# Attention's first batch worked in halves, its loads issued in the expert stage before it, and that stage's clears moved

## The chip, the cores and the metric

One core of a Trainium2 chip runs the whole program. The metric is the device time in microseconds (us) of one execution.

## The reference, cut to what matters

```python
x = x + 0.5 * ffn(layernorm(x), gate_w, w1, w2)     # 16 experts, 2 per token, capacity 1280
x = x + attn(layernorm(x), W_qkv, b_qkv)            # causal, one head of width 256
x = x + 0.5 * ffn(layernorm(x), gate_w, w1, w2)
```

x is 8 x 1024 x 256 in float32. In `ffn` each token goes to two of 16 experts (256 -> 512 -> 256 with an exact GELU), each expert takes at most 1280 picks, and the two results come back with their weights. The layer norms are per token over 256 values.

## The kernel before, in words

The program is a row of blocks, and all engines meet at the end of each: constants; `route_phase` (first routing); `expert_phase` "m1" (first experts); `attention_phase` "at"; `expert_phase` "m2" (second experts). Semaphores order the work inside a block, and each engine runs its instructions in the order in which they are written. DMAs are issued by two engines: SP issues the plain ones, all on one queue; POOL (GpSimd) issues the indirect ones (gathers and scatters) and has small arithmetic between them.

**m1** works through 8 pairs of experts (`body(i)`, the last with `i is end`), 10 groups of 256 rows to a pair (`j` from 0 to 9, `GPE` = 5 groups to an expert). For each group TensorE transposes the gathered rows, multiplies up, and multiplies down; ACT and DVE split each operand into a high and a low float32r part; ACT copies the result to one of five buffers `m_yo`. On SP's queue stand, per group, `store(i, j)` (L827, the result to `y1`; a store waits for ACT's copy), and per pair two weight loads of 1 MB each at j = 0 and j = 5 (L810, L811) and two `clear` calls (L821) at j = 2 and j = 7. A clear writes 1440 KB of empty rows to `rows`, which the *second* routing fills during attention; no one in m1 reads them. At the end of m1 SP waits for its last stores (L849) and its clears (L850), and then the engines meet (L802 in the trace, the block's end).

**at** works through 8 batches of 1024 tokens, which are 8 tiles of 128 rows. Of the first batch, before `bodies`, this has to be done:

- SP: `load_xa(0)` (L1241, x into `at_xa`, in halves of 512 KB), `at_raw_w` (L1269, 768 KB), two biases (L1271, L1272), then the stores of x1 and the loads of the next batch, each behind a wait.
- POOL: 16 gathers of expert results into eight buffers `at_yb` (`gather_y(0, 0)`, `gather_y(0, 1)`, L1306), then `scale(0)`, which is `norm_factors` (L182 to L189: four small instructions, a power among them at L184), then `bias(0, 0)` (L1296) and the first eight gathers of batch 1.
- DVE: for each pair of tiles `combine` (L1570: x plus weighted gathers) and `norm_stats` (L1580), then `norm_mean_var(0)` (L1589) over all eight tiles, then the preparation of the attention weights (L1694 to L1699: scale, high part, low part), then `low_x` (L1596) and `low_qk` (L1605).
- ACT: `norm` (L1479), `high_x` (L1487), `high_qk` (L1497).
- PE: `turn_x(0)` (L1359: four units of four 128x128 transposes into banks 0 to 3), then `qk(0)` (L1367: eight units of six matmuls of 512 columns, into bank `u % 4`). Units 0 to 3 use the first 512 tokens (tiles 0 to 3), units 4 to 7 the second 512. Then `v(0)`, which waits for the last `low_qk`.

In the later batches this same work is spread inside the body of the batch before, so only the first batch's stands alone.

Of the kernel before, what the change touches and what calls it, by code (L numbers as in the profile page):

```python
# [26 lines left out]
P = 128  # L27
# [59 lines left out]


def setup_constants(nc, ctx, s, gate_wT):

# [27 lines left out]
    s.raw2_0 = sb("raw2_0", [P, FC, D], F32)  # L118
    s.preloaded = ctx.enter_context(nc.semaphore("preloaded"))
    s.psum = ctx.enter_context(nc.psum_tensor("psum", [P, 8 * BANK], F32))  # L120

# [55 lines left out]

def norm_factors(pool, s, mv, vareps, rstd, shift, sem, c):

    n = c * NORM_STEPS  # L180
    stand_alone(pool, s)
    pool.tensor_scalar(vareps[:], mv[:, :, 1], EPS, None, ALU.add).then_inc(sem, 1)  # L182
# [3 lines left out]
    pool.tensor_tensor(vareps[:], mv[:, :, 0], rstd[:], ALU.mult).then_inc(sem, 1)  # L186
    pool.wait_ge(sem, n + 3)
    stand_alone(pool, s)
    pool.tensor_scalar(shift[:], vareps[:], -1.0, None, ALU.mult).then_inc(sem, 1)  # L189


class Router:
# [143 lines left out]
    def pool_scale(self, pool, c):  # L336

        pool.wait_ge(self.meanvar, c + 1)
        norm_factors(pool, self.s, self.mv, self.vareps, self.rstd, self.shift, self.scaled, c)

# [394 lines left out]
def expert_phase(nc, s, name, rows, stream=None):  # L735
# [6 lines left out]
    with ExitStack() as ctx:  # L742
# [59 lines left out]
        with nc.Block() as block:  # L802
            @block.sync
            def _(sp):
# [319 lines left out]
def attention_phase(nc, s, name):  # L1124
# [6 lines left out]
    with ExitStack() as ctx:  # L1131
# [6 lines left out]
        r = Router(nc, ctx, s, f"{name}_route", s.out, s.rows, banks=[7], last_banks=list(range(7)))  # L1138
        xa = sb("xa", [P, TPC, D], F32)
        xan = sb("xan", [P, TPC, D], F32)  # L1140
# [9 lines left out]
        wl = sb("wl", [P, DC, 3 * D], F32R)  # L1150
        bqk = sb("bqk", [P, 2 * DC], F32)
        bv = sb("bv", [P, D], F32)
        qkh = sb("qkh", [P, 2 * DC, SEQ], F32R)
# [10 lines left out]
        x2 = r.xc  # L1164
        raw_w = sb("raw_w", [P, DC, 3 * D], F32)
        w_in = sem("w_in")
        w_ok = sem("w_ok")
        xa_in = [sem(f"xa_in{h}") for h in range(2)]
        y_in = [sem(f"y_in{q}") for q in range(NYB // 2)]
# [59 lines left out]
        def routed(b):  # L1229
            return b > 0  # L1230

        with nc.Block() as block:
            @block.sync
            def _(sp):
# [49 lines left out]
            def _(pool):  # L1286
                def scale(b):

                    pool.wait_ge(meanvar, b + 1)
                    norm_factors(pool, s, mv, vareps, rstd, shift, scaled, b)  # L1290

# [38 lines left out]
                gather_y(0, 1)  # L1330
                scale(0)
                pool.wait_ge(w_in, 16 * 3)
# [15 lines left out]
            def _(pe):  # L1348
                def turn_x(b, units=range(XT)):

                    for u in units:
                        pe.wait_ge(normed, b * TPC + 2 * u + 2)

                        if not (isinstance(b, int) and b == 0):
                            pe.wait_ge(exped, b * TPC - (1 if u < 2 else 0))
                        out = bank[u]
# [105 lines left out]

                turn_x(0)
                pe.wait_ge(w_ok, 3)
                qk(0)
                bodies(pe, body)
# [6 lines left out]
            def _(act):  # L1473
                def norm(b, tiles):
                    if 0 in tiles:
                        act.wait_ge(scaled, b * NORM_STEPS + NORM_STEPS)
                        after(act, x_turned, b * XT)
# [4 lines left out]
                def high_x(b, units=range(XT)):  # L1482
                    if 0 in units:
                        after(act, projected, b * PROJ)
                    for u in units:
                        act.wait_ge(x_turned, b * XT + u + 1)
                        act.activation(xTh[:, :, 2 * u * P:(2 * u + 2) * P],  # L1487
                                       bank[u].rearrange("p (d t) -> p d t", d=DC),
                                       ACT.Copy).then_inc(x_hi, 1)

                def high_qk(b):
                    after(act, scored, b * TPC)
                    for u in range(PROJ_QK):
                        m, t = u % (2 * DC), u // (2 * DC)
# [65 lines left out]
            def _(dve):  # L1560
# [16 lines left out]
                def norm_stats(b, tiles):  # L1577
                    for j in tiles:
                        dve.wait_ge(combined, b * (TPC // 2) + j // 2 + 1)
                        last = dve.bn_stats(stats[:, j, :], xa[:, j, :])  # L1580
                    if TPC - 1 in tiles:
                        last.then_inc(stat, 1)

                def norm_mean_var(b):
                    dve.wait_ge(stat, b + 1)
                    after(dve, normed, b * TPC)
                    stand_alone(dve, s)
                    for j in range(TPC):
                        last = dve.bn_aggr(mv[:, j, :], stats[:, j, :])  # L1589
                    last.then_inc(meanvar, 1)  # L1590

                def low_x(b, units=range(XT)):
                    for u in units:
                        dve.wait_ge(x_hi, b * XT + u + 1)
                        cols = slice(2 * u * P, (2 * u + 2) * P)
                        dve.tensor_tensor(xTl[:, :, cols],  # L1596
                                          bank[u].rearrange("p (d t) -> p d t", d=DC),
                                          xTh[:, :, cols].bitcast(F32), ALU.subtract).then_inc(x_lo, 1)
# [145 lines left out]
```

## Time and profile before

| | |
|---|---|
| median of 3 runs | 1662.36 us (1660.89 to 1668.02) |
| profiled execution, its own time | 1665.55 us |
| its span, first to last instruction | 1663.8 us |
| mean granted TensorE clock | 0.928 of full speed |
| busy share of the span: PE, DVE, ACT, POOL | 88%, 66%, 42%, 50% |
| DMA over the span | 233.33 MB, 140 GB/s |

The span has four stretches: routing to about 168 us, m1 to 622.6, attention to 1207, m2 to the end. Busy shares are shares of one engine's time; the granted clock is a share of TensorE's full 2.4 GHz, so 0.50 is its lower level of 1.2 GHz. Times in rows are counted from the span's first instruction.

### The profile page before, as it was taken

What the parts mean: (1) busy time and instruction counts of PE and PEld (TensorE: products, weight loads), DVE (VectorE), ACT (ScalarE), POOL (GpSimd) and SP (SyncE); (2) the same over time, 40 slices, a digit from 0 to 9 for tenths busy, and PEclk for the clock granted to TensorE, in tenths of its full rate; (3) what the DMA queues carried; (4) which work ended last, traced back from release to release, by engine and by line L of the source; (5) the groups of instructions that cost most, each with busy time, mean ns of one, the idle gap of its engine ahead of it and who ended that gap; (6) DMA issues with size and microseconds to landing.
All of it is one profiled execution on the core that took longest, in us unless ns stands there. A gap on an engine that the chain in (4) does not pass through costs nothing. (4 is left out here: it accounts for less than half of the span.)

```text
span 1663.8 us, 32392 instructions
## 1 busy us (share of the span) xinstructions
PE 1457.5 (88%) x10972; PEld 1376.6 (83%) x10973; DVE 1090.4 (66%) x2829; ACT 690.5 (42%) x1348; POOL 836.3 (50%) x809
## 2 busy tenths in 40 slices
PE   4887799999999972899988989998189999999995
PEld 4664799999999972788877888887089999999995
DVE  4998566666667644768777767765165666677663
ACT  3431334444344332454544544463044444454442
POOL 1534743434344306343766657654635556666665
PEclk9955899999999995999999999998589999999998
DMA  4440556556666436243434435422266766777753
GB/s 144 155 141 26 163 185 215 174 182 202 184 186 200 147 124 194 80 129 107 143 124 151 131 112 164 137 73 83 96 171 144 134 141 126 156 158 133 161 87 45
DMA packets 186175, 233.33 MB, mean 140 GB/s; under 512 B 15328, under 2 KB 164320, under 8 KB 186080
## 3 DMA queue, kind: packets, MB, share of 16 engines
q1 hardware_dynamic: 143072, 154.44, 29.4%
q0 software_dynamic: 43008, 77.63, 21.4%
q8 instruction: 58, 0.95, 0.2%
q14 instruction: 37, 0.30, 0.1%
HBM read 121.00 MB, written 111.02 MB: 139 GB/s over the span
## 5 line engine op out<-in xcount | busy, mean ns | idle before, releaser
L878 POOL DMA_INDIRECT out<-m_yo,m_xg x160 | 262.6, 1641 | 194.3 <-ACT m_yo L1060 109.3
L1005 PE MATMUL psum<-m_w2h,m_hh 128*128 128x256 f32 x1092 | 311.2, 285 | 0.0
L1005 PE MATMUL psum<-m_w2l,m_hh 128*128 128x256 f32 x1092 | 309.2, 283 | 0.0
L1005 PE MATMUL psum<-m_w2h,m_hl 128*128 128x256 f32 x1092 | 309.1, 283 | 0.0
L868 POOL DMA_INDIRECT m_xg<-rows,m_gidx x160 | 166.3, 1040 | 224.7 <-ACT m_yo L1055 192.6
L1045 ACT ACTIVATE m_h<-psum 128x512 f32<-128x512 f32 x320 | 189.1, 600 | 192.8 <-PE psum L978 190.7
L1078 DVE TENSOR_TENSOR m_xl<-psum,m_xh 128x512 fp32r<-128x512 f32 x160 | 110.4, 690 | 198.3 <-ACT m_xh L1037 197.9
L978 PE MATMUL psum<-m_xh,m_w1h 128*128 128x256 f32 (+1 forms) x1112 | 236.3, 294 | 0.6 <-DVE m_xl L1078 0.6
L1090 DVE TENSOR_TENSOR m_hl<-m_h,m_hh 128x512 fp32r<-128x512 f32 x320 | 222.8, 696 | 11.0
L978 PE MATMUL psum<-m_xl,m_w1h 128*128 128x256 f32 (+1 forms) x1112 | 225.1, 284 | 0.0
L978 PE MATMUL psum<-m_xh,m_w1l 128*128 128x256 f32 (+1 forms) x1112 | 224.9, 284 | 0.0
L1005 PEld LDWEIGHTS psum<-m_w2l,m_hh 128*128 128x128 f32 x1092 | 209.7, 192 | 0.0
L1005 PEld LDWEIGHTS psum<-m_w2h,m_hl 128*128 128x128 f32 x1092 | 209.7, 192 | 0.0
L1005 PEld LDWEIGHTS psum<-m_w2h,m_hh 128*128 128x128 f32 x1092 | 209.6, 192 | 0.0
L1088 DVE CAST m_hh<-m_h 128x512 fp32r<-128x512 f32 x320 | 141.7, 443 | 97.5 <-ACT m_h L1045 96.5
L1306 POOL DMA_INDIRECT at_yb<-y,pick_slot x128 | 125.2, 978 | 127.0 <-POOLq L802 55.2
L978 PEld LDWEIGHTS psum<-m_xh,m_w1h 128*128 128x128 f32 x1112 | 173.8, 194 | 1.0 <-DVE m_xl L1078 1.0
L978 PEld LDWEIGHTS psum<-m_xh,m_w1l 128*128 128x128 f32 x1112 | 174.4, 193 | 0.0
L978 PEld LDWEIGHTS psum<-m_xl,m_w1h 128*128 128x128 f32 x1112 | 174.3, 193 | 0.0
L484 POOL DMA_INDIRECT rows<-at_route_xn,at_route_to_slot x128 | 125.0, 976 | 39.7 <-issue 38.4
L953 PE MATMUL psum<-ident,m_xg 128*128 128x128 f32 x546 | 85.1, 279 | 53.9 <-DMA m_xg<-rows 34.9
L1037 ACT ACTIVATE m_xh<-psum 128x512 fp32r<-128x512 f32 x160 | 95.4, 596 | 79.9 <-PE psum L953 79.2
(210 smaller groups left out, 3019.1 us busy)
## 6 DMA issues: line engine op xcount, KB each, us to landing
rows<-m_empty SPq DMA_DIRECT2D x16, 1440.0 KB, 6.3
m_xg<-rows SPq DMA_DIRECT2D x80, 288.0 KB, 3.4
y<-m_yo SPq DMA_DIRECT2D x80, 256.0 KB, 2.3
raw<-w SPq DMA_DIRECT2D x32, 512.0 KB, 5.0
m_raw<-w SPq DMA_DIRECT2D x32, 512.0 KB, 5.2
r_xc<-x SPq DMA_DIRECT2D x16, 512.0 KB, 4.2
rows<-r_xn SPq DMA_DIRECT2D x8, 1024.0 KB, 7.4
at_xa<-x SPq DMA_DIRECT2D x16, 512.0 KB, 5.0
```

Of the source, the lines that this page charges most:

```text
L484: pool.indirect_dma_start(self.rows[:, :], bass.IndirectOffsetOnAxis(self.to_slot[:, g:g + 1], axis=0), self.xn_of(c)[:, j, :], None,).the ...
L868: pool.indirect_dma_start(xg[b][:, t, :], None, rows[:, :], bass.IndirectOffsetOnAxis(gidx[j // GPE][:, k:k + 1], axis=0),).then_inc(gathe ...
L878: pool.indirect_dma_start(stream[:, :], bass.IndirectOffsetOnAxis(xg[j % NXG][:, t, TOKEN:TOKEN + 1].bitcast(U32), axis=0), yo[b][:, t, :] ...
L953: last = pe.transpose(px[j % 2][:, k * P:(k + 1) * P], xg[b][:, t, d * P:(d + 1) * P], s.ident[:])
L978: last = pe.matmul(out, a[w][:, d, f * P:(f + 1) * P], b[p][:, d, 0:n_rows], start=(n == 0), stop=(n == 3 * DC - 1))
L1005: last = pe.matmul(out, a[p][:, f, t * P:(t + 1) * P], b[w][:, f, :], start=(n == 0), stop=(n == 3 * FC - 1))
L1037: act.activation(xh[j % 2][:], px[j % 2].rearrange("p (d t) -> p d t", d=DC), ACT.Copy).then_inc(x_hi, 1)
L1045: act.activation(h[p][:, 2 * q:2 * q + 2, :], ph[p][:, q * BANK:(q + 1) * BANK].rearrange("p (f t) -> p f t", f=2), ACT.Gelu).then_inc(act ...
L1078: dve.tensor_tensor(xl[j % 2][:].rearrange("p d t -> p (d t)"), px[j % 2], xh[j % 2][:].bitcast(F32).rearrange("p d t -> p (d t)"), ALU.su ...
L1088: dve.tensor_copy(hh[p][:, rows, :], h[p][:, rows, :]).then_inc(h_hi, 1)
L1090: dve.tensor_tensor(hl[p][:, rows, :], h[p][:, rows, :], hh[p][:, rows, :].bitcast(F32), ALU.subtract).then_inc(h_lo, 1)
L1306: pool.indirect_dma_start(yb[g % NYB][:], None, s.y1[:, :], bass.IndirectOffsetOnAxis(s.pick_slot[:, at:at + 1], axis=0),).then_inc(y_in[g ...
```

## The change

It has four parts.

1. **Loads.** The attention's first x (both halves), `raw_w` and the two biases get buffers and semaphores that live through the whole program, and SP issues their five DMAs in m1, in the last pair at j = 5 (`preload_attention`), right behind that group's store. They are gone from attention's beginning.
2. **Clears.** The two clears of a pair are issued at j = 1 and j = 3 in place of 2 and 7.
3. **Halves.** For batch 0, statistics, mean and variance, norm factors and `norm` work on tiles 0 to 3 and then on tiles 4 to 7. On POOL `scale_half(0)` and `scale_half(1)` both stand behind all 16 gathers. PE's order is: transposes of units 0 and 1, `qk` units 0 and 1, transposes of units 2 and 3 (now into banks 4 and 5, as banks 2 and 3 are needed by `qk`), `qk` units 2 to 7. ACT and DVE have matching orders.
4. **Weights.** DVE prepares the attention weights (L1694 to L1699) before its first `combine` and not after the last statistics.

```diff
+    def preload_attention(self, sp):
+        for h in range(2):
+            sp.dma_start(self.xa[:, h * HALF:(h + 1) * HALF, :], self.x[h * HALF * P:(h + 1) * HALF * P, :].rearrange(
+                "(j p) d -> p j d", p=P)).then_inc(self.xa_in[h], 16)
+        sp.dma_start(self.raw_w[:], self.wqkvT.rearrange("(c p) e -> p c e", p=P)).then_inc(self.at_w_in, 16)
+        with self.nc.allow_non_contiguous_dma("a bias per partition, once"):
+            sp.dma_start(self.bqk[:], self.bqkv[0:2 * D].rearrange("(m p) -> p m", p=P)).then_inc(self.at_w_in, 16)
+        sp.dma_start(self.bv[:], self.bqkv[2 * D:3 * D].partition_broadcast(P)).then_inc(self.at_w_in, 16)
...
-def norm_factors(pool, s, mv, vareps, rstd, shift, sem, c):
-    n = c * NORM_STEPS
+def norm_factors(pool, s, mv, vareps, rstd, shift, sem, n, tiles=slice(0, TPC)):
...
-    pool.tensor_tensor(rstd[:], vareps[:], s.minus_half[:], ALU.pow).then_inc(sem, 1)
+    pool.tensor_tensor(rstd[:, tiles], vareps[:, tiles], s.minus_half[:, tiles], ALU.pow).then_inc(sem, 1)
... (expert_phase, SP)
-                        if j % GPE == 2 and first:
-                            clear(i * 2 + j // GPE)
+                        if j in (1, 3) and first:
+                            clear(i * 2 + j // 2)
+                        if first and i is end and j == GPE:
+                            s.preload_attention(sp)
... (attention_phase)
+        HALVES = (slice(0, HALF), slice(HALF, TPC))
+        def turn_bank(b, u):
+            return bank[u + 2 if b == 0 and u >= XT // 2 else u]
+        def norm_parts(b, h=1):
+            return h + 1 if b == 0 else b + 2
... (SP)
-                load_xa(0)
-                sp.dma_start(raw_w[:], s.wqkvT.rearrange("(c p) e -> p c e", p=P)).then_inc(w_in, 16)
-                with nc.allow_non_contiguous_dma("a bias per partition, once"):
-                    sp.dma_start(bqk[:], s.bqkv[0:2 * D].rearrange("(m p) -> p m", p=P)).then_inc(w_in, 16)
-                sp.dma_start(bv[:], s.bqkv[2 * D:3 * D].partition_broadcast(P)).then_inc(w_in, 16)
... (POOL)
+                def scale_half(h):
+                    pool.wait_ge(meanvar, norm_parts(0, h))
+                    norm_factors(pool, s, mv, vareps, rstd, shift, scaled, h * NORM_STEPS, HALVES[h])
...
-                scale(0)
+                scale_half(0)
+                scale_half(1)
... (PE, in qk)
-                            pe.wait_ge(x_lo, b * XT + max(XT // 2, u + 1))
+                            pe.wait_ge(x_lo, b * XT + (max(XT // 2, u + 1) if b else XT // 2))
+                        elif b == 0:
+                            pe.wait_ge(x_lo, XT)
...
-                turn_x(0)
+                turn_x(0, [0, 1])
                 pe.wait_ge(w_ok, 3)
-                qk(0)
+                qk(0, [0, 1])
+                turn_x(0, [2, 3])
+                qk(0, range(2, PROJ_QK))
... (ACT)
                 norm(0, range(0, 4))
                 high_x(0, [0, 1])
                 norm(0, range(4, 8))
+                act.wait_ge(w_ok, 1)
+                high_qk(0, [0, 1])
                 high_x(0, [2, 3])
-                act.wait_ge(w_ok, 1)
-                high_qk(0)
+                high_qk(0, range(2, PROJ_QK))
... (DVE: the four weight instructions now stand ahead of this)
-                for u in range(TPC // 2):
-                    combine(0, u)
-                    norm_stats(0, (2 * u, 2 * u + 1))
-                norm_mean_var(0)
+                for h in range(2):
+                    for u in range(h * HALF // 2, (h + 1) * HALF // 2):
+                        combine(0, u)
+                        norm_stats(0, (2 * u, 2 * u + 1))
+                    norm_mean_var(0, h)
-                low_x(0)
-                low_qk(0)
+                low_x(0, [0, 1])
+                low_qk(0, [0, 1])
+                low_x(0, [2, 3])
+                low_qk(0, range(2, PROJ_QK))
```


## Rows read from the trace of the kernel before

**Rows 1.** Windows: length, busy (count) of PE, PEld, DVE, ACT, POOL; clock, DMA share, GB/s.

```profile
189.00:622.00 433.00, 421.27 (x3546) 419.05 (x3544) 279.45 (x449) 176.33 (x313) 159.83 (x164) 1.00 0.59 182
622.50:652.00 29.50, 0.00 (x0) 0.00 (x0) 13.70 (x36) 0.50 (x1) 18.89 (x21) 0.50 0.60 191
652.00:672.00 20.00, 16.23 (x64) 12.76 (x64) 8.74 (x12) 11.43 (x20) 12.39 (x12) 0.78 0.44 131
672.00:1100.00 428.00, 391.58 (x2655) 351.21 (x2656) 312.18 (x931) 213.68 (x440) 250.71 (x267) 0.98 0.40 127
```

**Rows 2.** Timeline of SP: start us, us, engine, line, DMA, count.

```profile
600.63 0.37 SPq L827 DMA_DIRECT2D y<-m_yo  x1
...
613.11 0.47 SPq L821 DMA_DIRECT2D rows<-m_empty  x1
615.71 1.71 SPq L827 DMA_DIRECT2D y<-m_yo  x2
622.67 0.94 SPq L1241 DMA_DIRECT2D at_xa<-x  x2
```

**Rows 3.** SP's waits, 616 to 623 us: us in total, times, longest.

```profile
SPq L849 <- DMA y<-m_yo: 4.7, 2, 4.1
```

**Rows 4.** DMA issues of 615 to 620 us, then the whole page's: KB, median us to landing.

```profile
y<-m_yo SPq DMA_DIRECT2D x2, 256.0 KB, 5.7
...
rows<-m_empty SPq DMA_DIRECT2D x16, 1440.0 KB, 6.3
y<-m_yo SPq DMA_DIRECT2D x80, 256.0 KB, 2.3
...
m_raw<-w SPq DMA_DIRECT2D x32, 512.0 KB, 5.2
```

**Rows 5.** Timeline of POOL at attention's beginning: [idle before <- what ended it].

```profile
623.33 0.95 POOL L1306 DMA_INDIRECT at_yb<-y,pick_slot  x1 [55.21 <-POOLq L802]
...
642.49 0.94 POOL L1306 DMA_INDIRECT at_yb<-y,pick_slot  x1 [0.31 <-issue]
647.99 0.27 POOL L182 TENSOR_SCALAR at_vareps<-at_mv 128x8 f32<-128x8 f32 x1 [4.56 <-DVE at_mv L1589]
648.35 2.35 POOL L184 TENSOR_TENSOR at_rstd<-at_vareps,minus_half 128x8 f32<-128x8 f32 x1
...
651.21 0.26 POOL L189 TENSOR_SCALAR at_shift<-at_vareps 128x8 f32<-128x8 f32 x1 [0.20 <-POOL at_vareps L186]
```

**Rows 6.** Timeline of DVE, the same stretch.

```profile
645.33 0.88 DVE L1570 SCALAR_TENSOR_TENSOR at_xa<-at_yb,pick_wt,at_xa 128x256 f32<-128x256 f32 x2 [1.84 <-DMA at_yb<-y,pick_slot]
...
648.20 0.96 DVE L1697 CAST at_wh<-at_raw_w 128x1536 fp32r<-128x1536 f32 x1
649.20 1.76 DVE L1699 TENSOR_TENSOR at_wl<-at_raw_w,at_wh 128x1536 fp32r<-128x1536 f32 x1
...
655.41 0.69 DVE L1596 TENSOR_TENSOR at_xTl<-psum,at_xTh 128x512 fp32r<-128x512 f32 x1 [0.29 <-ACT at_xTh L1487]
```

**Rows 7.** Timelines of ACT and PE, the same stretch.

```profile
651.50 2.08 ACT L1479 ACTIVATE at_xan<-at_xa,at_shift,at_rstd 128x256 f32<-128x256 f32 x4 [35.11 <-POOL at_shift L189]
...
656.41 2.10 PE L1359 MATMUL psum<-ident,at_xan 128*128 128x128 f32 x8 [1.66 <-ACT at_xan L1479]
...
672.10 0.38 PE L1367 MATMUL psum<-at_wh,at_xTh 128*128 128x256 f32 x1 [1.56 <-DVE at_qkl L1605]
```

**Rows 8.** Timelines in m1: a gather of POOL and the DVE instruction beside it.

```profile
266.63 1.84 POOL L868 DMA_INDIRECT m_xg<-rows,m_gidx  x1 [1.45 <-ACT m_yo L1055]
...
266.44 1.22 DVE L1103 TENSOR_TENSOR m_w2l<-m_raw,m_w2h 128x1024 fp32r<-128x1024 f32 x1
```

**Rows 9.** Line L184 (power), ns min/median/max, first and last start.

```profile
L184 POOL TENSOR_TENSOR at_rstd<-at_vareps,minus_half x8: 1669/1676/2352, 648.3 to 1079.1; 128x8 f32<-128x8 f32 x8
```

**Rows 10.** Timeline of POOL in attention's first body, and at attention's end.

```profile
683.69 0.97 POOL L1306 DMA_INDIRECT at_yb<-y,pick_slot  x1 [15.15 <-DVE at_xa L1570]
...
1179.50 1.05 POOL L484 DMA_INDIRECT rows<-at_route_xn,at_route_to_slot  x1 [1.02 <-DVE at_route_to_slot L527]
```

More of the change, by code:

```diff
@@ L119, in setup_constants @@
     s.preloaded = ctx.enter_context(nc.semaphore("preloaded"))
+    s.xa = sb("xa", [P, TPC, D], F32)
+    s.raw_w = sb("raw_w", [P, DC, 3 * D], F32)
+    s.bqk = sb("bqk", [P, 2 * DC], F32)
+    s.bv = sb("bv", [P, D], F32)
+    s.nc = nc
+    s.xa_in = [ctx.enter_context(nc.semaphore(f"xa_in{h}")) for h in range(2)]
+    s.at_w_in = ctx.enter_context(nc.semaphore("at_w_in"))
     s.psum = ctx.enter_context(nc.psum_tensor("psum", [P, 8 * BANK], F32))
@@ L175 @@
 NORM_STEPS = 4
-def norm_factors(pool, s, mv, vareps, rstd, shift, sem, c):
-    n = c * NORM_STEPS
+def norm_factors(pool, s, mv, vareps, rstd, shift, sem, n, tiles=slice(0, TPC)):
     stand_alone(pool, s)
-    pool.tensor_scalar(vareps[:], mv[:, :, 1], EPS, None, ALU.add).then_inc(sem, 1)
+    pool.tensor_scalar(vareps[:, tiles], mv[:, tiles, 1], EPS, None, ALU.add).then_inc(sem, 1)
     pool.wait_ge(sem, n + 1)
-    pool.tensor_tensor(rstd[:], vareps[:], s.minus_half[:], ALU.pow).then_inc(sem, 1)
+    pool.tensor_tensor(rstd[:, tiles], vareps[:, tiles], s.minus_half[:, tiles], ALU.pow).then_inc(sem, 1)
     pool.wait_ge(sem, n + 2)
-    pool.tensor_tensor(vareps[:], mv[:, :, 0], rstd[:], ALU.mult).then_inc(sem, 1)
+    pool.tensor_tensor(vareps[:, tiles], mv[:, tiles, 0], rstd[:, tiles], ALU.mult).then_inc(sem, 1)
     pool.wait_ge(sem, n + 3)
     stand_alone(pool, s)
-    pool.tensor_scalar(shift[:], vareps[:], -1.0, None, ALU.mult).then_inc(sem, 1)
+    pool.tensor_scalar(shift[:, tiles], vareps[:, tiles], -1.0, None, ALU.mult).then_inc(sem, 1)
 class Router:
@@ L338, in pool_scale @@
         pool.wait_ge(self.meanvar, c + 1)
-        norm_factors(pool, self.s, self.mv, self.vareps, self.rstd, self.shift, self.scaled, c)
+        norm_factors(pool, self.s, self.mv, self.vareps, self.rstd, self.shift, self.scaled, c * NORM_STEPS)
     def act_norm(self, act, c, tiles=range(TPC)):
@@ L1150, in attention_phase @@
         wl = sb("wl", [P, DC, 3 * D], F32R)
[L1151 to L1152 removed]
+        bqk = s.bqk
+        bv = s.bv
         qkh = sb("qkh", [P, 2 * DC, SEQ], F32R)
@@ L1164, in attention_phase @@
         x2 = r.xc
-        raw_w = sb("raw_w", [P, DC, 3 * D], F32)
-        w_in = sem("w_in")
+        raw_w = s.raw_w
+        w_in = s.at_w_in
         w_ok = sem("w_ok")
-        xa_in = [sem(f"xa_in{h}") for h in range(2)]
+        xa_in = s.xa_in
         y_in = [sem(f"y_in{q}") for q in range(NYB // 2)]
@@ L1287, in scale @@
                 def scale(b):
-                    pool.wait_ge(meanvar, b + 1)
-                    norm_factors(pool, s, mv, vareps, rstd, shift, scaled, b)
+                    pool.wait_ge(meanvar, norm_parts(b))
+                    norm_factors(pool, s, mv, vareps, rstd, shift, scaled, (norm_parts(b) - 1) * NORM_STEPS)
+                def scale_half(h):
+                    pool.wait_ge(meanvar, norm_parts(0, h))
+                    norm_factors(pool, s, mv, vareps, rstd, shift, scaled, h * NORM_STEPS, HALVES[h])
                 def bias(b, h):
@@ L1474, in norm @@
                 def norm(b, tiles):
-                    if 0 in tiles:
-                        act.wait_ge(scaled, b * NORM_STEPS + NORM_STEPS)
+                    if 0 in tiles or b == 0:
+                        act.wait_ge(scaled, norm_parts(b, tiles[0] // HALF) * NORM_STEPS)
                         after(act, x_turned, b * XT)
@@ L1487, in high_x, with high_qk @@
                         act.activation(xTh[:, :, 2 * u * P:(2 * u + 2) * P],
-                                       bank[u].rearrange("p (d t) -> p d t", d=DC),
+                                       turn_bank(b, u).rearrange("p (d t) -> p d t", d=DC),
                                        ACT.Copy).then_inc(x_hi, 1)
-                def high_qk(b):
-                    after(act, scored, b * TPC)
-                    for u in range(PROJ_QK):
+                def high_qk(b, units=range(PROJ_QK)):
+                    if 0 in units:
+                        after(act, scored, b * TPC)
+                    for u in units:
                         m, t = u % (2 * DC), u // (2 * DC)
@@ L1580, in norm_stats, with norm_mean_var @@
                         last = dve.bn_stats(stats[:, j, :], xa[:, j, :])
-                    if TPC - 1 in tiles:
+                    if TPC - 1 in tiles or (b == 0 and HALF - 1 in tiles):
                         last.then_inc(stat, 1)
-                def norm_mean_var(b):
-                    dve.wait_ge(stat, b + 1)
+                def norm_mean_var(b, h=1):
+                    dve.wait_ge(stat, norm_parts(b, h))
                     after(dve, normed, b * TPC)
                     stand_alone(dve, s)
-                    for j in range(TPC):
+                    for j in range(h * HALF, (h + 1) * HALF) if b == 0 else range(TPC):
                         last = dve.bn_aggr(mv[:, j, :], stats[:, j, :])
```

6 lines of the change are left out of this document (3 added, 3 removed).

## The prediction

> **What bounds the kernel now.** I read the windows by stage first. In m1 TensorE is busy 421.27 of 433 us at full clock, and from 672 us on, in attention, 391.58 of 428 us at 0.98; but from 622.5 to 652 us it does nothing, and from 652 to 672 us it works at a clock of 0.78 [rows 1]. So m1 and attention's bodies are bound by TensorE and its own order, and the change works on the hole between them. Then I read that hole from its start. SP's timeline shows a clear issued at 613.11 us and the last two stores at 615.71 us; SP can issue its first attention DMA only at 622.67 us [rows 2]. SP's waits name the cause: 4.7 us at L849, for `y1` stores [rows 3]. These two stores took 5.7 us to land, where the 80 of the stage take 2.3 us in the median [rows 4]. They were issued on the same queue 2.6 and more us behind a clear of 1440 KB, which itself takes 6.3 us in the median. The merged row says that both issues ended at 615.71 + 1.71 = 617.42 us, and the second starts at 616.4 us (the line's last start), so it lands at about 616.4 + 5.7 = 622.1 us. That landing ends m1.
>
> The second part of the hole is attention's own start. POOL issues its 16 gathers from 623.33 to 642.49 + 0.94 = 643.43 us, one in 1.25 us. The last lands and is used from 645.33 us [rows 6]; statistics of all eight tiles follow, and only then POOL starts the factors, after 4.56 us of waiting, at 647.99 us, and ends them at 651.21 + 0.26 = 651.47 us [rows 5]. ACT has waited 35.11 us for that and starts at 651.50 us; the last work that TensorE does without a break starts at 656.41 us, and `v(0)`, the body's first product, at 672.10 us [rows 7].
>
> **The change part by part.** The sum is made of what TensorE's start in attention moves.
>
> *Clears.* At j = 1 and 3 the last clear is issued before the store of j = 5, which stands at 600.63 us [rows 2]. Nothing large is then in front of the last two stores. I price their landing at the stage's median, 2.3 us: 5.7 - 2.3 = **3.4 us earlier** for the meeting of the engines. The bounds are 0 (if something else holds them) and 3.6. In m1 itself the clears cost nothing that TensorE sees: gathers are issued seven groups ahead, stores have five buffers, and a group takes 433 / 80 = 5.4 us [rows 1].
>
> *Loads.* Five DMAs, 1.9 MB, go behind the store of j = 5. SP's issues are some 0.4 to 0.6 us each, 2.5 us in all, while SP waits several us for its next store; nothing stands behind them but four stores. By the clear's rate (1440 KB in 6.3 us [rows 4]) they are there 8 or 9 us later, at about 610 us, well before the last stores. What it gives: the first gathers of attention no longer share the DMA engines with 1.9 MB. But the 16 gathers are bound by their issue, so the first ones' landing only matters where POOL waits for `combine` to free a buffer, or is stretched: 643.43 - 623.33 = 20.10 us against 15 x 1.25 + 0.95 = 19.70 us. **0.4 us.**
>
> *Weights.* DVE's preparation (0.96 us cast and 1.76 us subtraction, two inputs in SBUF [rows 6]) now runs at attention's first moment. It is no longer beside the power, and it is off the path there. It is instead beside POOL's first two or three gathers. Two rows say what that does. In m1 a gather that began 0.19 us into a 1.22 us subtraction of two SBUF operands took 1.84 us and not 0.95, 0.9 us more for 1.03 us of overlap [rows 8]. In before, the power stood beside exactly this work and took 2.352 us, where the eight of this line have a median of 1.676 [rows 9]. So the gathers, which are the path, lose something: the subtraction of 1.76 us covers about 1.45 us of gathers' own time, at 0.9 for each: **1.3 us later**; bounds 0 and 1.8. And the power gets back 0.68, taken as **0.7 us earlier**.
>
> The Trainium skill (SBUF — State Buffer, Who interferes with whom) has it otherwise: a subtraction with two SBUF inputs holds back only GpSimd instructions that read SBUF, and descriptor generation would be stopped by a cast in a two-port mode instead. By that the cast's 0.96 us would be lost and not the subtraction's 1.76, and the sum would be some 0.4 us better; the row of the gather beside the subtraction speaks against the rule.
>
> *Halves.* `scale_half(0)` stands behind all gathers, so it starts when the last is issued and not when the last has landed, been combined and counted. The first half's statistics are long there: its last gather is issued about 10 us before. POOL's 4.56 us of waiting go, but for the 0.08 us that stand between any two of its instructions: **4.5 us earlier**. Each half's four instructions I price as the whole's, with the power at 1.68: 3.48 - 0.67 = 2.81 us. If the power's time goes with its columns, 0.8 us less; that is the bound on that side. Four instructions are added on POOL; behind them stand `bias(0, 0)` and batch 1's gathers, of which see below.
>
> So ACT's start moves by 3.4 + 0.4 - 1.3 + 0.7 + 4.5 = 7.7 us, to 643.8 us. From there to the end of the second `low_x` before were 655.41 + 0.69 - 651.50 = 4.6 us, and now `qk` may start at once with units 0 and 1, at 643.8 + 4.6 = 648.4 us, while before TensorE's unbroken work began at 656.41 us: 8.0 us. That work is the same: eight transposes' worth and eight `qk` units, in another order, 672.10 - 656.41 = 15.7 us with the last wait. I take the same slow first part for it, since the clock was at 0.50 until 652 us [rows 1] and the engine again has a first piece of transposes and a short break before it.
>
> Does the second half come in time? Last gather issued at 640.0, landed and used from 642.8, statistics to 645.1, factors to 648.1, ACT's norm to 650.2 us. TensorE wants these tiles after units 0 and 1. Before, its 8 transposes and the first six matmuls took from 656.41 to about 660.8; two units from 648.4 us end at some 653 us. There are 2 to 3 us in hand. ACT and DVE have the splits of units 0 and 1 ahead of `high_x` and `low_x` of the second half; units 2 and 3 need only the first half, 2.7 us of work, and cover that. POOL's `bias(0, 0)` and batch 1's gathers come earlier by some 2 to 3 us only, less than TensorE, but in the first body POOL waits 15.15 us for DVE [rows 10], so there is room.
>
> *After it.* Everything behind is ordered by TensorE: at attention's end POOL's last scatters wait for DVE's slots, and those hang on the last batch [rows 10]. I expect the shift to reach the end whole. **Sum: 7.7 to 8.0, taken as 7.9 us.** The profiled execution took 1665.55 us by its own time, 3.2 us more than the median 1662.36. 1665.55 would become 1657.7; as the sum is a difference inside one stretch, I take it from the median: 1662.36 - 7.9 = **1654.5 us**.
>
> **The rivals.** A measurement of this kernel can tell about 0.5% from no change; that is 8.3 us, or 1654.05 us, right beside the forecast.
>
> *A. More (0.17).* The gathers are not stretched (+1.3) and the power goes with its columns (+0.8): 10.0 us, 1652.4 us. For it: the 16 gathers before, with `combine` beside them, kept to 1.25 us each. Against it: [rows 8], which is the same kind of subtraction.
>
> *B. m1's end stays (0.10).* The last stores land late for another reason (the five loads, or the two stores themselves at the same time on the queue): 3.4 us less, 1657.9 us. Against it: 2.3 us in the median for 80 stores [rows 4].
>
> *C. The halves give nothing (0.10).* The second half's chain decides, because ACT or DVE stands in it: ACT's second norm starts at 648.1 against 651.50 us, a gain of 3.4 us, 1659.0 us. It needs the 2 to 3 us in hand above to be gone.
>
> *D. The clock (0.04).* With its work in three pieces TensorE stays at the lower clock through all of `qk`: six units of 1.36 us take twice that, 8.2 us lost, -0.3 us in all, 1662.7 us. Before, the stretch with one break had 0.78 in the mean [rows 1].
>
> *E. Slower (0.04).* Now the two clears stand close to the weight load at j = 0. On SP's one queue these are 6.3 + 6.3 + 5.2 + 5.2 = 23 us of single landings [rows 4] within four groups of 5.4 us, and the stores between them land late; ACT must wait when a store takes longer than five groups, 27 us. Then each of the eight pairs loses the excess. To end 0.5% above before, 7.9 + 8.3 = 16.2 us must be lost, 2.0 us in each pair, so stores that take 29 us. The backlog that these numbers give is under 10 us.
>
> **How the numbers follow.** The forecast itself has 0.55; its own range is 1652.9 to 1656.1 us, from its price bounds and the spread of the median. The range for 8 in 10 goes from 1651.0 (A, and a little) to 1659.5 us (B and C). Faster by over 0.5%: A, and under half of the forecast's case (0.25): 0.42. Within 0.5%: the rest of the forecast (0.30), B, C and D: 0.54. Slower: 0.04.
>
> **What the profile after would show.** Right: SP's last wait at L849 about 1 to 2 us after the last issue and stores at 2.3 us; POOL's first gather at 619.9 us; gathers 1 and 2 at 1.2 to 1.9 us beside L1699's successor; the first factor instruction 0.1 us behind the last gather, at 641 us; ACT's norm at 643.8 us; `qk` units 0 and 1 from 648.4 us, `v(0)` at 664.1 us; m1's windows unchanged. Wrong: stores still at 5 us (B), TensorE idle before the transposes of units 2 and 3 (C), a clock of 0.5 past 655 us (D), ACT waiting for stores in m1 (E), a later window that gives the shift back.

## The result, and the profile after

The changed kernel takes 1648.54 us in the median (1645.76 to 1649.69, 4 runs), the kernel before, run beside it, 1662.82 us (1660.89 to 1668.02). The ratio is 0.9909, with a 95% interval of 0.9886 to 0.9931: 14.3 us less. The forecast was 1654.5 us, 7.9 less, and its range ended at 1651.0. The profiled execution after took 1645.76 us by its own time and spans 1644.0.

First the windows by stage, with the columns of [rows 1]. They are cut at the end of TensorE's work in m1, at the first gather, at ACT's first norm of attention and at `v(0)`.

```profile
189.00:612.50 423.50, 421.35 (x3547) 419.26 (x3545) 278.69 (x449) 175.45 (x312) 158.59 (x163) 1.00 0.63 190
612.50:616.80 4.30, 0.18 (x1) 0.10 (x1) 0.57 (x3) 0.75 (x2) 0.00 (x0) 1.00 0.36 122
616.80:641.40 24.60, 0.00 (x0) 0.00 (x0) 13.08 (x30) 1.14 (x3) 18.42 (x20) 0.50 0.36 107
641.40:661.50 20.10, 17.02 (x65) 13.32 (x65) 8.99 (x16) 10.80 (x18) 14.50 (x16) 0.76 0.59 183
661.50:1090.00 428.50, 395.23 (x2715) 353.83 (x2716) 318.14 (x953) 216.41 (x444) 250.95 (x268) 0.99 0.40 127
```

The first row is the surprise. It holds the same work of TensorE as the first of [rows 1], 421 us with 3547 matmuls against 3546, at the same clock, but ends at 612.5 us, where before TensorE's last matmul of the stage, the one with 16 columns at L942, starts at 615.53 us and here at 612.51. Its rows, before and after:

```profile
615.53 0.18 PE L942 MATMUL psum<-ident_bf,ones_bf 128*128 128x16 bf16 x1 [0.53 <-DVE m_hl L1090]
```

```profile
612.51 0.18 PE L961 MATMUL psum<-ident_bf,ones_bf 128*128 128x16 bf16 x1 [0.54 <-DVE m_hl L1109]
```

So 3.0 us were won inside m1, in a stage that I had left out of the sum. The windows cannot show where. The waits of TensorE can, before and then after, from 189 to 616 us (total, times, longest):

```profile
PE psum L953 <- issue: 4.7, 3, 1.7
PE psum L942 <- DVE m_hl L1090: 0.5, 1, 0.5
```

```profile
PE psum L972 <- issue: 1.4, 3, 0.6
PE psum L961 <- DVE m_hl L1109: 0.5, 1, 0.5
```

Three breaks whose releaser is "issue", which is nothing that the profile names, went from 4.7 to 1.4 us. One of them, at the same turn from one pair to the next, in the timelines before and after:

```profile
402.27 0.65 PE L953 MATMUL psum<-ident,m_xg 128*128 128x128 f32 x4 [1.66 <-issue]
```

```profile
401.37 0.65 PE L972 MATMUL psum<-ident,m_xg 128*128 128x128 f32 x4 [0.57 <-issue]
```

At a turn of a pair TensorE's sequencer first reads two numbers from SBUF, how many picks each of the next two experts has (`pe.value_load(s.chosen_by[...])`, L1019 before, L1038 after), and its instructions stand behind that. The line's own view, from 399 to 402 us, before and after (ns min/median/max of the two reads, first and last start):

```profile
L1019 PEldq TENSOR_LOAD <-chosen_by x2: 633/854/1074, 399.5 to 401.0; - x2
```

```profile
L1038 PEldq TENSOR_LOAD <-chosen_by x2: 301/309/317, 399.7 to 400.5; - x2
```

A clear was issued 4.2 us before the first of these reads, at 395.29 us, and clears take 6.3 us to land [rows 4]. After the change no clear is near. All seven turns of before, in one line:

```profile
L1019 PEldq TENSOR_LOAD <-chosen_by x14: 298/312/1331, 237.8 to 563.4; - x14
```

Six of the 14 reads are slow, 0.61 to 1.33 us. They are those of the three turns with a break, at 399.5, 510.0 and 561.7 us, which begin 4.0 to 4.3 us behind the issue of a clear. At the other four turns that clear was issued 7.7 to 9.5 us before, and all eight reads take 0.30 to 0.31 us. That is still only a coincidence in time; the experiments below make it more.

Now the hole between the stages, SP's timeline first:

```profile
587.07 0.47 SPq L838 DMA_DIRECT2D rows<-m_empty  x1
...
598.01 1.08 SPq L92 DMA_DIRECT2D xa<-x  x2
...
603.79 9.98 SPq L844 DMA_DIRECT2D y<-m_yo  x4
```

The last clear is gone from the end, and the last stores are followed by a wait of 1.8 us at L868, against 4.7 in [rows 3]:

```profile
SPq L868 <- DMA y<-m_yo: 1.8, 2, 1.1
```

POOL's timeline, which answers to [rows 5]:

```profile
616.81 1.69 POOL L1335 DMA_INDIRECT at_yb<-y,pick_slot  x1 [50.60 <-POOLq L819]
618.81 1.49 POOL L1335 DMA_INDIRECT at_yb<-y,pick_slot  x1 [0.30 <-issue]
620.60 0.95 POOL L1335 DMA_INDIRECT at_yb<-y,pick_slot  x1 [0.30 <-issue]
...
636.85 0.95 POOL L1335 DMA_INDIRECT at_yb<-y,pick_slot  x1 [0.30 <-issue]
637.87 0.39 POOL L199 TENSOR_SCALAR at_vareps<-at_mv 128x4 f32<-128x4 f32 x1
638.34 1.04 POOL L201 TENSOR_TENSOR at_rstd<-at_vareps,minus_half 128x4 f32<-128x4 f32 x1
...
642.03 0.23 POOL L199 TENSOR_SCALAR at_vareps<-at_mv 128x4 f32<-128x4 f32 x1 [1.80 <-DVE at_mv L1625]
```

DVE's weight preparation beside the first gathers, and its last `combine`, which answer to [rows 6]:

```profile
616.73 0.96 DVE L1729 CAST at_wh<-raw_w 128x1536 fp32r<-128x1536 f32 x1
617.72 1.76 DVE L1731 TENSOR_TENSOR at_wl<-raw_w,at_wh 128x1536 fp32r<-128x1536 f32 x1
...
639.65 0.88 DVE L1606 SCALAR_TENSOR_TENSOR xa<-at_yb,pick_wt,xa 128x256 f32<-128x256 f32 x2 [1.48 <-DMA at_yb<-y,pick_slot]
```

ACT and TensorE, which answer to [rows 7]:

```profile
640.26 2.08 ACT L1513 ACTIVATE at_xan<-xa,at_shift,at_rstd 128x256 f32<-128x256 f32 x4 [26.89 <-POOL at_shift L206]
...
645.01 0.76 PE L1397 MATMUL psum<-at_xTh,at_wh 128*128 128x512 f32 x1 [1.50 <-DVE at_xTl L1632]
...
650.26 1.42 PE L1389 MATMUL psum<-ident,at_xan 128*128 128x128 f32 x8
661.45 0.39 PE L1397 MATMUL psum<-at_wh,at_xTh 128*128 128x256 f32 x1 [1.56 <-DVE at_qkl L1641]
```

`v(0)` starts 672.10 - 661.45 = 10.65 us earlier. Its parts, each the difference of two rows:

| part | before, us | after, us | won, us | forecast, us |
|---|---|---|---|---|
| TensorE's last matmul in m1 | 615.53 | 612.51 | 3.0 | 0 |
| from there to the first gather | 7.80 | 4.30 | 3.5 | 3.4 |
| first gather to the end of the last one's issue | 20.10 | 20.99 | -0.9 | 0.4 - 1.3 |
| from there to ACT's norm | 8.07 | 2.46 | 5.6 | 4.5 + 0.7 |
| ACT's norm to TensorE's unbroken work | 4.91 | 4.75 | 0.2 | 0.3 |
| that work, to `v(0)` | 15.69 | 16.44 | -0.75 | 0 |

What is left of the medians' 14.3 us, 3 to 4 us by this pair of traces, comes after `v(0)`.

### The profile page after: what moved, and what is told of

The parts are those of the page before. It is cut to its first block and busy times, and to the rows that moved or that the text cites. A ratio compares the mean times of both kernels' runs of the same rounds, so it can differ in the third digit from the quotient of the medians.

```text
span 1644.0 us, 32403 instructions
## 1 busy us (share of the span) xinstructions
PE 1450.4 (88%) x10972; PEld 1368.4 (83%) x10973; DVE 1089.7 (66%) x2829; ACT 690.2 (42%) x1348; POOL 837.8 (51%) x813
## 5 line engine op out<-in xcount | busy, mean ns | idle before, releaser
L1079 ACT ACTIVATE m_yo<-psum,m_xg 128x256 f32<-128x256 f32 x160 | 67.1, 471 | 147.6 <-PE psum L1024 147.4
```

What stands on the lines that cost most here:

```text
L1079: act.activation(yo[y][:, t, :], po[j % 2][:, t * D:(t + 1) * D], ACT.Copy, scale=xg[b][:, t, bass.ds(i * 2 + D + w, 1)]).then_inc(weighte ...
```

## The experiments

Landmarks used below: "first gather" is POOL's first in attention, "body 0" is the start of DVE's first `low_v` (674.46 us before, 663.82 after; 2.4 us behind `v(0)`), and the "later stretch" runs from there to SP's first DMA of m2.

### Both kernels again

> The changed kernel once more. Up to v(0) the traces of before and after differ by 10.65 us (body 0's first low part at 674.46 against 663.82 us), and from there to the second experts' start by another 8.3 us (533.0 against 524.7 us), in which the clock record of before has five dips to half clock inside the bodies and that of after two. Theory 1 (the dips come and go from one execution to the next): the ratio of the medians is nearer to 10.65 us, 0.993 to 0.9935, and this profile's stretch from body 0 to the second experts lies anywhere from 524 to 533 us. Rival (the change itself removes dips): the stretch is again 524 to 526 us and the ratio 0.988 to 0.990.

> The kernel before, profiled once more, for its stretch from body 0 to the second experts' start (533.0 us with five dips in the bodies). Theory 1 (dips differ between executions): another number of dips, a stretch of 524 to 533 us. Rival (the dips belong to the kernel): five dips again at the same places, 532 to 534 us. Up to v(0) both expect the same times as in the first trace, with TensorE's three breaks of 1.4 to 1.7 us in the first experts.

> The changed kernel a third time, beside weights_in_m1 on one chip. Body 0's first low part at 663.5 us, within 0.5 us of the first two; median 1648.6 us. For the later stretch: low clock of 3 to 14 us in the bodies and a length of 523 us and half of that.

Measured: after_again 1648.61 us against 1662.01 us, ratio 0.992 (0.9907 to 0.9932); after_third on another chip 1648.7 us against 1660.83 us, 0.9933 (0.9919 to 0.9946). Body 0 starts at 663.27 and 663.32 us, so with the first trace at 663.5 us in the mean; before_again has it at 675.12 us, with the first at 674.8. The early part of the gain is 11.3 us and steady to half a us. The later stretch is 524.7, 527.5 and 528.3 us after, 533.0 and 531.05 us before. So the first trace pair showed too large a later gain (8.3 us); of the medians there is 3.0, 2.1 and 0.8 us left in the three comparisons.

### The clears alone, and everything but the clears

The kernel before with one edit:

```diff
-                        if j % GPE == 2 and first:
-                            clear(i * 2 + j // GPE)
+                        if j in (1, 3) and first:
+                            clear(i * 2 + j // 2)
```

> The kernel before with one edit: the clears at j = 1 and 3. Theory (a clear in flight at the turn of a pair holds up TensorE's next instructions, and the last clear holds up the last stores): the three breaks of 1.4 to 1.7 us in the first experts shrink to 0.3 to 0.6 us, 3.1 us; the last stores land in 2.3 us and not 5.7, 3.4 us; attention's first gather 6.5 us earlier, at 616.8 us; v(0) 6.5 us earlier. Rival (the breaks are a matter of where the code lies, or of chance): only 3.4 us, first gather at 619.9 us. Ratio 0.996 against 0.998.

Measured: 1655.22 us against 1662.01, ratio 0.9962 (0.9949 to 0.9976), 6.8 us. The three breaks are 0.56, 0.58 and 0.33 us (4.7 us before, 1.5 us now), the first gather is at 616.49 us, 6.84 us earlier, body 0 at 667.22 us. The rival's 619.9 us is out. This one edit is half of the whole gain.

The changed kernel with the reverse of that edit:

> The changed kernel with all clears at j = 2 and 7 as before; loads, halves and early weights stay. If the parts add up: the first experts' breaks and the late landing come back (3.0 + 3.4 us), first gather at 623.3 us, body 0's first low part at 670.0 us (663.5 in after, 674.8 before). From there to the end: theory 1 (the later stretch is ruled by how many times the clock falls, and a kernel whose attention starts late has more of that): a median of 1657.5 us, as 1662.3 - 674.8 = 987.5 us on top of 670. Theory 2 (the halves or the loads make the later stretch shorter): 1655.0 us, with after's 985.0.

Measured: 1658.18 us against 1660.83, ratio 0.9986 (0.9975 to 0.9996). Body 0 is at 673.34 us, 3.3 us later than the parts add up to. The first gather is at 627.13 us, 3.8 us *later* than in before, where the first experts are the same but for the five loads. The waits of TensorE in m1, and a window just behind the first break:

```profile
PE psum L972 <- issue: 5.8, 3, 2.1
```

```profile
402.00:406.00 4.00, 3.73 (x22) 3.74 (x23) 2.09 (x4) 1.20 (x2) 3.00 (x3) 0.66 0.55 179
```

The breaks are 1.7 to 2.1 us and not 1.4 to 1.7, for a reason that no run shows, and behind two of them the granted clock fell to its lower level for 3.4 us; in before it stayed at 1.00 behind the same breaks [rows 1]. From the first break's end to the second's it is 1.97 us longer than in before, of which the longer second break is 0.42; from the second's to the third's 1.79 us, of which 0.29. So the two falls cost some 1.5 us each. The parts don't add up by themselves: with slightly longer breaks the clock fell as well, though this one run doesn't show that their length alone decides it. The late landing at the stage's end is back too: from TensorE's last matmul to the first gather it is 7.82 us here (7.80 in before, 4.30 in after). The later stretch was 530.3 us here; the two theories for it stood 2.5 us apart, and with before itself 1.5 us lower on this chip than in the executions from which I took my numbers, neither is shown.

### Where in the pair the clear stands

The changed kernel, with the clears of all pairs but the last put elsewhere (the last pair keeps 1 and 3):

```diff
-                        if j in (1, 3) and first:
-                            clear(i * 2 + j // 2)
+                        if first and i is not end and j in (2, 7):      # clears_back_in_loop
+                            clear(i * 2 + j // GPE)
...
+                        if first and i is not end and j in (1, 9):      # clears_at_edge
+                            clear(i * 2 + j // 9)
...
+                        if first and i is not end and j in (1, 8):      # clears_j8
+                            clear(i * 2 + j // 8)
```

> The changed kernel with the clears at j = 2 and 7 again in all pairs but the last; the last pair keeps 1 and 3. Theory (a clear in flight at the turn of a pair holds TensorE): the breaks of 1.4 to 1.7 us come back, the first experts' TensorE work ends 3 us later than in after, at 615.5 us, the last stores still land in 2.3 us, first gather at 619.8 us. Rival (breaks are a matter of code position): first gather at 616.8 us as in after.

Measured: the breaks are back at 1.91, 2.04 and 1.61 us, and the first gather is at 621.69 us, not 616.8 (5 us later, 2 more than forecast; here too the clock fell once, for 3.4 us, behind the longest break). From TensorE's last matmul, at 617.39 us, to the first gather it is 4.30 us as in after: the last pair's clears are early here, so this gap goes with the last clear alone. 1654.38 us against 1662.01, ratio 0.9962 (0.9949 to 0.9975).

> The changed kernel with the second clear of a pair at j = 9 in all pairs but the last, so that each of seven turns of a pair has a clear in flight. In the traces so far TensorE reads two numbers (L1019 of before) from SBUF at each turn; each read takes 0.30 us, but 1.07 to 1.38 and 0.58 to 0.78 us at the three turns that a clear overlaps. Theory (the read is held by the transfer): the reads are slow at seven turns, the breaks sum to 8 to 12 us against 1.5 us in after, TensorE's last work in the first experts at 619 to 622 us and not 612.5 us. Rival (a matter of these three turns, whatever is in flight): slow at the same three at most, end at 612.5 to 615.5 us.

Measured: TensorE's last matmul in m1 is at 612.47 us, which is the rival's number, but neither idea was tested. All breaks are as in after, and the first gather is at 616.76 us:

```profile
PE psum L974 <- issue: 1.4, 3, 0.6
```

SP's timeline says why. A clear at j = 9 stands behind the store of that group, which waits for ACT, and so it went out at 402.73 us, while TensorE's reads of that turn were at 399.7 us. The experiment had put the transfer behind the reads and not over them. (1650.52 us, ratio 0.9929, 0.9913 to 0.9945.) So j = 8:

> The changed kernel with the second clear of a pair at j = 8 in all pairs but the last. In clears_at_edge (j = 9) the clears went out some 3 us after TensorE's reads at the turn, so nothing was in flight there, and nothing was slow; at j = 8 they go out before them. Theory (a read of two numbers from SBUF by TensorE is held while a clear is in flight): the reads at most or all of the seven turns take 1 to 1.4 and 0.6 to 0.8 us in place of 0.30; where that shows as a break it is 1.5 to 2 us; TensorE's last work in the first experts is at 615.5 us or later (612.5 in after). Rival (only where the clear stood at j = 7, by chance): 612.5 us.

Measured: the reads' line from 190 to 600 us, in after and then in clears_j8, and the waits of clears_j8:

```profile
L1038 PEldq TENSOR_LOAD <-chosen_by x14: 298/305/527, 238.0 to 560.7; - x14
```

```profile
L1040 PEldq TENSOR_LOAD <-chosen_by x14: 642/942/1072, 237.6 to 567.9; - x14
```

```profile
PE psum L974 <- issue: 9.8, 7, 1.7
```

All 14 reads of the seven turns are slow, the fastest takes 642 ns, and each turn has its break. TensorE's last matmul in m1 is at 620.40 us, 7.9 us later than in after, and the kernel takes 1656.94 us (ratio 0.9977, 0.9967 to 0.9986), against 1648.7 us of after on the same chip. With nothing changed but the clear's place, a clear over the reads makes them slow at whichever turn it falls. One thing is left over: in after a single read, the first at 559.8 us, took 0.53 us with no clear in flight, and the repeats have it at 0.50 and 0.58 us. Why a read of four bytes from SBUF waits for a transfer out of SBUF no run shows.

### Without the halves

The changed kernel with batch 0's statistics, factors, norm, transposes and `qk` whole, in the orders of before:

```diff
-                scale_half(0)
-                scale_half(1)
+                scale(0)
...
-                turn_x(0, [0, 1])
+                turn_x(0)
                 pe.wait_ge(w_ok, 3)
-                qk(0, [0, 1])
-                turn_x(0, [2, 3])
-                qk(0, range(2, PROJ_QK))
+                qk(0)
```

> The changed kernel with batch 0 worked whole, as before; loads, clears and the early weights stay. Theory (the halves are worth what stood between the last gather's issue and the factors, less the slow first units): first gather at 616.8 us as in after, factors only after all statistics, about 642.3 us, ACT's norm at 645.1 us, v(0) at 665.7 us, 4.2 us later than in after. Rival (the halves bring nothing, since TensorE works its first units at the lower clock either way): v(0) at 661.5 to 662.5 us.

Measured: POOL's first factor instruction, then TensorE's second transposes and `v(0)`:

```profile
642.70 0.24 POOL L199 TENSOR_SCALAR at_vareps<-at_mv 128x8 f32<-128x8 f32 x1 [4.77 <-DVE at_mv L1619]
```

```profile
650.38 2.10 PE L1388 MATMUL psum<-ident,at_xan 128*128 128x128 f32 x8 [1.66 <-ACT at_xan L1508]
666.38 0.39 PE L1396 MATMUL psum<-at_wh,at_xTh 128*128 128x256 f32 x1 [1.57 <-DVE at_qkl L1635]
```

The wait of 4.77 us stands again where it stood in before, and `v(0)` is 4.9 us later than in after (4.2 forecast). 1657.56 us against 1662.78, ratio 0.9967 (0.9955 to 0.998). That is a gain of 5.2 us, where after has 12.1 to 14.3: the medians lie 2 to 4 us further apart than the 4.9 us explain. The later stretch is 530.5 us here and 524.7 to 528.3 in after, so this remainder lies behind body 0, and no run shows its cause.

Set beside clears_only, this kernel also shows what the loads and the early weights do without the halves. ACT's norm starts at 645.48 against 644.64 us, `v(0)` at 666.38 against 664.85 us: the two parts together lost 0.8 us at the norm and 1.5 us at `v(0)`. The 16 gathers took 21.2 us for 20.0, and only 0.6 us of that came back between the last gather and the norm. These are single traces, and repeats of one kernel differ by up to 0.65 us at `v(0)`, so the size is rough. But the gain of the change is that of the clears and of the halves: the early weights, where they stand, bring none.

### The weights out of the gathers' way

The changed kernel with the four DVE instructions behind m1's last split; `wh`, `wl` and their semaphore live through the program:

```diff
                 in_turn(dve, 0, end, body)
+                if first:
+                    s.prepare_weights(dve)      # the four instructions of L1726 to L1731
```

> The changed kernel with the four weight instructions of DVE moved from attention's beginning to the end of the first experts, behind DVE's last split (612.4 us); their two outputs get buffers for the whole program. Theory (the subtraction beside the first two gathers stretches them): these gathers take 0.95 us each and not 1.69 and 1.49, the 16 take 19.7 us and not 21.0, v(0) is 1.3 us earlier than in after. Rival 1 (the cast does it and the rest is chance; the engines' meeting waits for DVE instead): DVE is done at 615.7 us, at the time of the last landing, so 0.3 to 1 us of it is lost at the meeting.

> weights_in_m1 again, beside the changed kernel on one chip. Theory (what it wins before v(0), 2.8 us, reaches the end): 1646 us, 2 to 3 us under after. Rival (won at the start, lost to the clock later): within 1 us of after.

Measured, POOL's first two gathers, with nothing of DVE beside them:

```profile
616.41 0.94 POOL L1353 DMA_INDIRECT at_yb<-y,pick_slot  x1 [50.64 <-POOLq L835]
617.66 0.94 POOL L1353 DMA_INDIRECT at_yb<-y,pick_slot  x1 [0.30 <-issue]
```

The 16 gathers take 19.8 us. Nothing is lost at the meeting: DVE is done at 615.3 us, and the first gather comes even 0.4 us earlier, which is within what after's own repeats show (616.35 and 616.49 us). `v(0)` is at 658.61 us, 2.8 us earlier than in after's first trace (2.3 us earlier than in its repeats) and not 1.3: 1.2 from the gathers, 0.4 at their start, and the rest because TensorE's clock rose while it was at the second `qk` unit and not behind it (the second transposes take 1.03 us and not 1.42). The medians are 1646.58 us (ratio 0.9904, 0.9889 to 0.9918) and, on one chip with after, 1645.33 against 1648.7 us. That is the fastest version here, by 3.4 us in that comparison.

### The first half's factors earlier still

On top of weights_in_m1, with ACT and DVE in matching orders (not shown):

```diff
-                gather_y(0, 1)
-                scale_half(0)
+                gather_y(0, 1, range(4))
+                scale_half(0)
+                gather_y(0, 1, range(4, NYB))
...
-                qk(0, [0, 1])
-                turn_x(0, [2, 3])
-                qk(0, range(2, PROJ_QK))
+                qk(0, range(4))
+                turn_x(0, [2, 3])
+                qk(0, range(4, PROJ_QK))
```

> As weights_in_m1, and POOL's factors of the first half stand behind 12 of the 16 gathers, units 0 to 3 of qk (first half only) run before the second half's transposes, and DVE's first low_x stands between the third and the fourth combine. Theory (POOL's order decides when TensorE can start, and TensorE can start early only with the four units that need no second half): ACT's norm at 634.0 us, units 0 to 3 from 638.6 us, last gather 2.4 us later, second norm at 645.6 us, v(0) at 656.5 to 657.5 us, 4 to 5 us earlier than in after. Rival (the second half is the chain): the last gather's delay of 2.4 us is paid, v(0) at 661 to 663 us.

Measured: my theory fell, and the rival's time was not met either.

```profile
633.10 2.08 ACT L1532 ACTIVATE at_xan<-xa,at_shift,at_rstd 128x256 f32<-128x256 f32 x4 [20.37 <-POOL at_shift L222]
```

```profile
649.56 0.80 PE L1416 MATMUL psum<-at_xTh,wh 128*128 128x512 f32 x1 [1.90 <-DVE at_xTl L1652]
658.24 0.39 PE L1416 MATMUL psum<-wh,at_xTh 128*128 128x256 f32 x1 [1.56 <-DVE at_qkl L1661]
```

ACT starts 5.6 us earlier than in weights_in_m1, as forecast, but `v(0)` only 0.4 us. TensorE now waits 1.90 us for the second half's low part: that half's last gather ends 2.1 us later, and its norm starts 2.3 us later, so it had become the chain. A second loss came with it. The granted clock, which had risen at 642.2 us, was at its lower level again from 649.1 to 652.5 us, around this wait; by the starts of the matmuls, 0.43 us apart there and 0.23 us before, that is an estimated 1.4 us. The median is 1646.83 us (0.9906, 0.9891 to 0.9921), no gain over weights_in_m1.

### The later stretch and the clock

The trace's record of the granted clock shows falls of 3.4 us (two of them together as 6.8) in attention's bodies, each beside a wait of TensorE of 2.1 to 4.5 us. Not every such wait has one: in after those of 2.2 us at 839.5, 901.4 and 1027.9 us have none. Across all 14 profiled executions:

| low clock between body 0 and body 7, us | executions | later stretch, us |
|---|---|---|
| 6.8 | after, after_again, after_third, weights_in_m1 | 524.7, 527.5, 528.3, 526.9 |
| 10.2 | clears_only, clears_at_edge, clears_j8, weights_again | 530.1, 528.8, 530.6, 528.4 |
| 13.6 | before_again, clears_back_in_loop, no_halves, early_half, clears_as_before | 531.05, 529.5, 530.5, 528.95, 530.3 |
| 20.5 | before | 533.0 |

The stretch goes with the low time by about half of it, from 526.9 us in the mean at 6.8 us to 533.0 at 20.5. The same kernel had 13.6 and 20.5 us (before) and 6.8 and 10.2 us (weights_in_m1), so part of it differs from one execution to the next. In the first trace of before, one such place, with 0.73 of the clock in the mean of the window:

```profile
975.00:982.00 7.00, 2.99 (x15) 2.79 (x14) 4.86 (x17) 0.00 (x0) 0.27 (x2) 0.73 0.13 42
```

Three executions of after had the least, 6.8 us each, and that fits the 0.8 to 3.0 us which the medians gain behind body 0; but whether the change brings it about, no run shows. It stays open.

## Why the prediction was wrong

**The step that failed** is, in its words, "In m1 itself the clears cost nothing that TensorE sees". I had argued it from buffers: gathers far ahead, stores with five buffers. These were right, and the term is still 3.0 us, since TensorE's sequencer reads two numbers from SBUF at each turn of a pair and three of seven turns had a clear in flight. clears_only wins it, clears_back_in_loop and clears_j8 lose it again. The view that would have shown the place was in the trace of before: the waits of TensorE in m1, with three breaks of "issue". The first of [rows 1] has them too, 433 - 421.27 = 11.7 us of idle time; about 6.5 of them lie behind TensorE's last matmul of the stage (615.5 to 622), and nearly all the rest are those 4.7 us of breaks and the 0.5 us of waiting for DVE.

**The end of m1** was right in mechanism and size: 3.5 us for 3.4, by the last clear (rival B is out): clears_only has the short gap with the loads still where they were, clears_as_before the long one with the loads in m1.

**The gathers** were right in sum and in both parts: 20.99 us for 19.70 + 1.3. By weights_in_m1 they take 19.8 us without the preparation, so it costs 1.2 us, and the loads were worth at most 0.3. That the subtraction does it shows in after: the second gather, from 618.81 us, has only the subtraction beside it, for 0.67 us, and takes 1.49 us for 0.95. What the cast adds at the first gather is at most some 0.1 us by the same rate. The Trainium skill (SBUF — State Buffer, Who interferes with whom) infers that descriptor generation is left alone by a two-input subtraction; for these gathers that does not hold, and the measurement decides. The same section of the Trainium skill states that such a subtraction contends with a GpSimd instruction that reads SBUF. That may be what is seen, since these gathers take their indices from `pick_slot` in SBUF, but no run here separates the two.

**The halves** were right: POOL's wait fell from 4.56 us to nothing, 4.9 us at `v(0)` by no_halves. The power was mis-sized: 1.04 us for four columns against 1.68 for eight, so most of it goes with the columns; I had put that in rival A. It gave 0.6 us, and ACT's start came 5.6 us nearer to the gathers for 5.2. Rival C (the second half is the chain) was wrong for this change, with ACT ready at 646.2 us and TensorE asking at 650.26, and right for early_half.

**TensorE's unbroken work** was taken as equal and took 0.75 us more: the clock was still low through two `qk` units and part of the transposes, 6.0 us of this work against 4.4 in before. Without m1's 3.0 us the table adds up to 7.65 us for the 8.0 forecast; that it comes so near is in part luck, as the way to the norm won 0.4 us more than forecast and this work lost 0.75 us that the forecast didn't have. Rival D, low to the end of `qk`, did not come. Rival E, slower by stores that land late, did not either: m1's work became shorter.

**After it**, the shift did reach the end whole, and 1 to 3 us more; the chance of "within 0.5%", 0.54, was the larger one and wrong because of the first step. Forecast with it, the sum is 7.9 + 3.0 = 10.9 us against 11.3 measured at body 0, and the time 1651.5 us against 1648.5. The rest, up to 3 us, lies in the later stretch, and its cause is open.

## What to carry to other kernels

When a sum is made of one hole, read the bound engine's waits in the neighbouring stages as well: three waits of 1.4 to 1.7 us with the releaser "issue" were worth 3.0 us, nearly as much as the late landing that stood in plain sight. A large transfer that nobody waits for has a place all the same, away from a stage's last stores and away from the moments when TensorE's sequencer reads a register from SBUF; moving one line was half of this gain. And when one half of a chain is brought forward by delaying the other, ask first how much the other has in hand: here 4 us, and spending half of it on later gathers left 0.4 us to win.

## What was not expected of the hardware

- TensorE's read of one number from SBUF took 0.30 to 0.32 us at 13 of 14 reads in after, and 0.64 to 1.07 us with a 1440 KB transfer from SBUF to DRAM in flight, at 14 of 14 reads in clears_j8; the longest, in clears_back_in_loop, took 1.38 us.
- Breaks of TensorE in full work of 1.4 to 1.7 us left its clock at 2.4 GHz in before; of four breaks of 1.9 to 2.1 us in clears_back_in_loop and clears_as_before, three (2.00, 2.04 and 2.09 us) were followed by 3.4 us at 1.2 GHz, and one of 1.91 us was not.
- The power on GpSimd took 1.04 us for 128x4 and 1.68 us for 128x8 elements.
